# Two quarters' relays as SBUF transfers, an early dense product, and an earlier third tail in a recommendation tower

### What is the reference?

```python
# e: 26 embedding rows of 64 for each of 512 samples, gathered from 26 tables
x = layer_norm(dense_t @ Wd.T, gd, bd)                        # 512 x 128
y = layer_norm(jnp.einsum('bnd,ed->bne', sparse_t, Ws), gs, bs)
y = jnp.einsum('bne,pn->bep', y, Wsi)
y = layer_norm(y, gsi, bsi)
T = jnp.concatenate([x[:, None, :], jnp.swapaxes(y, 1, 2)], axis=1)   # 33 vectors of 128
Z = jnp.einsum('bnd,bmd->bnm', T, T)
Zflat = Z[:, TRIL_I, TRIL_J]                                  # 528 pairs
z = layer_norm(Zflat @ Wl.T, gl, bl)                          # 384 of 512 dimensions kept
h = jnp.concatenate([z, r_dense_t], axis=1)                   # 384 + 256
h = jnp.maximum(h @ W_top1 + b_top1, 0.0)                     # 512
h = jnp.maximum(h @ W_top2 + b_top2, 0.0)                     # 256
y = h @ W_top3
```

### What does the change do?

The cross products of the first two quarters go from `crossed` to `pairsT` by 20 transfers a quarter, SBUF to SBUF, each row 32 values long. VectorE then overlays the upper half in one instruction a quarter. `permute` and its copies remain for the third and the fourth quarter. `crossed` keeps two quarters. The dense part of the first layer is computed for three quarters at once, one of four output tiles in each of the steps 3 to 6, kept in SBUF with its bias and added by VectorE. The second layer's bias is added by VectorE for three quarters. The tails of the first two quarters start one step later than before, the third's one step earlier, at the end of a step. Products of zeros are placed otherwise in steps 2 to 7 and added at the end. Where a step has no new rows, `stage_m` goes first. The normed product `tx` is written in two halves.

```diff
+RELAYED = 2
+RELAYS = BLOCK * (LANES + 1)
-        WARM = {2: 1, 3: 1, 4: 1, 5: 3, 6: 3}
+        WARM = {2: 2, 4: 2, 5: 2, 6: 2, 7: 3}
+        DENSE1 = {3: 0, 4: 1, 5: 2, 6: 3}
-        LINK = 7
-        Z_STEP = 8
-        TOP1 = 9
-        TOP2 = 10
+        LINK = [FIRST[0] + 8, FIRST[1] + 8, FIRST[2] + 6]
+        MEANS = [FIRST[0] + 8, FIRST[1] + 8, FIRST[2] + 7]
+        Z_STEP = [FIRST[0] + 9, FIRST[1] + 9, FIRST[2] + 7]
+        TOP1 = [FIRST[0] + 10, FIRST[1] + 10, FIRST[2] + 8]
+        TOP2 = [FIRST[0] + 11, FIRST[1] + 11, FIRST[2] + 9]
...
             n = s - LAG_Z
-            if not 0 <= n < ALL or (UNITS[n].at + UNITS[n].size) % SIZE:
+            if not FIRST[RELAYED] <= n < ALL or (UNITS[n].at + UNITS[n].size) % SIZE:
...
+            for q in range(RELAYED):
+                sp.wait_ge(cross_copied, FIRST[q + 1])
+                for b4 in range(BLOCK):
+                    rows, cols = slice(PROJ * b4, PROJ * (b4 + 1)), slice(GROUPS * b4, GROUPS * (b4 + 1))
+                    sp.dma_start(pairsT[0:PROJ, q, LANE_Q, cols], crossed[rows, q, ONE, :]).then_inc(relaid[q], 16)
+                    for j in range(LANES):
+                        count = SLOTS if j == LANES - 1 else LANE_Q
+                        lo = 1 + LANE_Q * j
+                        sp.dma_start(pairsT[PROJ * j:PROJ * (j + 1), q, 0:count, cols],
+                                     crossed[rows, q, lo:lo + count, :]).then_inc(relaid[q], 16)
...
+            def overlay(q):
+                if q == 0:
+                    dve.wait_ge(upper_in, 16)
+                dve.wait_ge(relaid[q], 16 * RELAYS)
+                dve.copy_predicated(pairsT[:, q, 0:PAIR_TILES, :],
+                                    upper_sb[:, :, None].broadcast_to([P, PAIR_TILES, QB]),
+                                    pairsT[:, q, PAIR_TILES:LANE_Q, :]).then_inc(overlaid, 1)
...
+                q = quarter_at(s + 1, LINK)
+                if q is not None and q < RELAYED:
+                    overlay(q)
...
+            def first_dense(c):
+
+                if c == 0:
+                    pe.wait_ge(dense1_in, 16 * (1 + KD))
+                after(pe, dense1_ready, c)
+                for k in range(KD):
+                    mm = pe.matmul(pL[:, 0:LAST * QB], w1_sb[:, KZ + k, P * c:P * (c + 1)], dense_sb[:, k, 0:LAST * QB],
+                                   start=k == 0, stop=k == KD - 1)
+                mm.then_inc(dense1_made, 1)
...
+            def before_last(s):
+
+                if s == LINK[LAST - 1]:
+                    link(LAST - 1, -1, PAIR_TILES)
+                if s == Z_STEP[LAST - 1]:
+                    transpose_z(LAST - 1)
+                if s == TOP1[LAST - 1]:
+                    top1(LAST - 1, 0, K1)
+                if s == TOP2[LAST - 1]:
+                    top2(LAST - 1)
...
             def top2(q):
                 pe.wait_ge(h1_ready, q + 1)
-                top2_bias()
...
             def finish():
+                keep_warm(pZ, 1)
                 link(LAST, -1, PAIR_TILES)
                 pe.wait_ge(pW_free, LAST + 1)
                 top2_bias()
+                keep_warm(pX, 2)
                 transpose_z(LAST)
...
+            def sum_h1(q):
+                dve.wait_ge(top1_done, q + 1)
+                if q == 0:
+                    dve.wait_ge(dense1_ready, K1)
+                dve.tensor_tensor(h1_sum[:, :, :], pW[:, :].rearrange("p (c b) -> p c b", c=K1),
+                                  dense1[:, :, QB * q:QB * (q + 1)], ALU.add).then_inc(h1_summed, 1)
```

More of the change, by code:

```diff
@@ L157, in tower @@
         tx = sb("tx", [E, 2 * QB, CROSS])
-        crossed = sb("crossed", [P, QUARTERS, CROSS, GROUPS])
+        crossed = sb("crossed", [P, 2, CROSS, GROUPS])
         pairsT = sb("pairsT", [P, QUARTERS, SLOTS, QB])
@@ L185, in tower @@
         w2_sb = sb("w2_sb", [P, K1, H2])
-        b2_sb = sb("b2_sb", [1, H2])
+        b2_rep = sb("b2_rep", [P, H2])
         w3_rep = sb("w3_rep", [P, H2])
@@ L195, in tower @@
         hz = sb("hz", [P, KZ, QB])
+        dense1 = sb("dense1", [P, K1, (QUARTERS - 1) * QB])
+        h1_sum = sb("h1_sum", [P, K1, QB])
         h1 = sb("h1", [P, K1, QB])
+        h2_sum = sb("h2_sum", [QB, H2])
         h2 = sb("h2", [QB, 2, H2])
@@ L217, in tower @@
         upper_in = sem("upper_in")
+        dense1_in = sem("dense1_in")
         top_in = sem("top_in")
@@ L271, in tower @@
         upper_ready = sem("upper_ready")
+        relaid = [sem(f"relaid{q}") for q in range(RELAYED)]
+        overlaid = sem("overlaid")
         linked = sem("linked")
@@ L279, in tower @@
         hz_ready = sem("hz_ready")
+        dense1_made = sem("dense1_made")
+        dense1_ready = sem("dense1_ready")
         top1_done = sem("top1_done")
+        h1_summed = sem("h1_summed")
+        h2_summed = sem("h2_summed")
         h1_ready = sem("h1_ready")
@@ L328, in last_use, with quarter_at @@
             return max(n for n, u in enumerate(UNITS) if u.q == q and pair in [seg[0] for seg in u.segments()]) + 1
-        def quarter_at(s, offset):
-            return next((q for q in range(LAST) if s - FIRST[q] == offset), None)
+        def quarter_at(s, steps):
+            return steps.index(s) if s in steps else None
         def hz_bank(q, k):
             return pZ if q == LAST and k < HZ_ON_ACT else pL
[L336 to L340, removed]
         def part_columns(q, r, lo, hi):
@@ L389, in _ @@
             sp.dma_start(upper_sb[:, :], upper).then_inc(upper_in, 16)
+            sp.dma_start(b1_sb[:, :], b1).then_inc(dense1_in, 16)
+            for k in range(KZ, KTOP):
+                sp.dma_start(w1_sb[:, k, :], w1[:, k, :]).then_inc(dense1_in, 16)
             sp.wait_ge(gathered[3], landed(3))
-            sp.dma_start(b1_sb[:, :], b1).then_inc(top_in, 16)
             sp.dma_start(gl_sb[:, :], gl).then_inc(top_in, 16)
             sp.dma_start(bl_sb[:, :], bl).then_inc(top_in, 16)
-            for k in range(KTOP):
+            for k in range(KZ):
                 sp.dma_start(w1_sb[:, k, :], w1[:, k, :]).then_inc(top_in, 16)
-                if k == 2:
+                if k == 1:
                     sp.wait_ge(gathered[4], landed(4))
@@ L517, in permute @@
                 pe.wait_ge(cross_copied, crossed_by(part))
-                if part == 0:
-                    pe.wait_ge(sx_ready, 1)
-                after(pe, upper_ready, part)
+                after(pe, upper_ready, part - PARTS * RELAYED)
                 for b4 in range(BLOCK):
@@ L533, in link @@
                     after(pe, hz_ready, q)
-                    pe.wait_ge(upper_ready, PARTS * (q + 1))
+                    if q < RELAYED:
+                        pe.wait_ge(overlaid, q + 1)
+                    else:
+                        pe.wait_ge(upper_ready, PARTS * (q + 1 - RELAYED))
                     if q == 0:
+                        pe.wait_ge(sx_ready, 1)
                         pe.wait_ge(pW_free, 1)
+                        pe.wait_ge(dense1_ready, K1)
                         pe.wait_ge(wl_ready, PAIR_TILES)
@@ L549, in transpose_z, with last_dense @@
                 mm.then_inc(z_transposed, 1)
[L551 to L558, removed]
+            def first_dense(c):
[6 more added lines that the diff above has]
+                mm.then_inc(dense1_made, 1)
+            def last_dense():
+                pe.wait_ge(y2_ready, ALL)
+                for c in range(K1):
+                    for k in range(KD):
+                        pe.matmul(TOP1_BANKS[c], w1_sb[:, KZ + k, P * c:P * (c + 1)],
+                                  dense_sb[:, k, LAST * QB:BATCH], start=k == 0, stop=False,
+                                  skip_group_check=True)
             def top1(q, lo, hi):
                 pe.wait_ge(hz_ready, q + 1)
+                pe.wait_ge(pW_free, q + 1)
                 for c in range(lo, hi):
                     for k in range(KZ):
-                        mm = pe.matmul(top1_out(q, c), w1_sb[:, k, P * c:P * (c + 1)], hz[:, k, :],
-                                       start=False, stop=k == KZ - 1 and c == K1 - 1, skip_group_check=True)
+                        mm = pe.matmul(pW[:, QB * c:QB * (c + 1)], w1_sb[:, k, P * c:P * (c + 1)], hz[:, k, :],
+                                       start=c == 0 and k == 0, stop=k == KZ - 1 and c == K1 - 1, skip_group_check=True)
                 if hi == K1:
@@ L569, in top2_bias @@
             def top2_bias():
-                pe.matmul(pW[:, 0:H2], ones[0:1, :], b2_sb[:, :], start=True, stop=False)
+                pe.matmul(pW[:, 0:H2], ones[0:1, :], b2_rep[0:1, :], start=True, stop=False)
             def top2(q):
                 pe.wait_ge(h1_ready, q + 1)
-                top2_bias()
                 for k in range(K1):
-                    mm = pe.matmul(pW[:, 0:H2], h1[:, k, :], w2_sb[:, k, :], start=False, stop=k == K1 - 1)
+                    mm = pe.matmul(pW[:, 0:H2], h1[:, k, :], w2_sb[:, k, :], start=k == 0, stop=k == K1 - 1)
```

(100 more changed lines are left out.)

6 lines of the change are left out of this document (3 added, 3 removed).

### Where does the old version spend its time?

One profiled execution on the slowest core, in us unless ns is written; L12 is line 12 of the kernel. 1 busy time (PEld: TensorE's weight loads), 2 busy tenths in 40 slices (PEclk: granted clock), 3 DMA queues, 4 the chain that ended last, 5 costly groups with the idle time before them and its releaser, 6 DMA issues.

```text
span 186.5 us, 5487 instructions
## 1 busy us (share of the span) xinstructions
PE 162.6 (87%) x2205; PEld 110.9 (59%) x2205; DVE 128.8 (69%) x292; ACT 79.0 (42%) x219; POOL 105.1 (56%) x108
## 2 busy tenths in 40 slices
PE   6834787898599996999999999999999997988594
PEld 3523545365337563649796574879757395773193
DVE  4872847899556898769888887999888486420502
ACT  3111144274315376717559271765827156410100
POOL 2777778877778777777877887777770000000000
PEclk9996579999789999999999999999999999999859
DMA  4664165511111111111111111111110000000000
GB/s 106 177 206 137 27 190 165 146 28 27 30 25 28 25 28 25 30 26 27 32 30 26 23 32 21 33 27 26 32 21 11 0 4 5 4 2 0 0 0 0
DMA packets 7954, 8.30 MB, mean 44 GB/s; under 512 B 3998, under 2 KB 4697, under 8 KB 7929
## 3 DMA queue, kind: packets, MB, share of 16 engines
q0 software_dynamic: 3328, 3.41, 9.0%
q1 hardware_dynamic: 4457, 4.49, 8.0%
q10 hardware_dynamic: 144, 0.05, 0.1%
HBM read 7.94 MB, written 0.00 MB: 43 GB/s over the span
## 4 chain that ended last, share of the span: by engine, by line
PE 41%; POOL 18%; issue 15%; DVE 14%; ACT 8%; DMA 2%; DVEq 0%; ACTq 0%
POOL emb L360 18%; PE pL L540 7%; PE pL L410 4%; DVE y L941 4%; PE pT L472 3%; PE pX L524 3%; PE pM L484 3%; PE pW L576 3%; ACT sq L717 3%; PE pL L538 2%; PE pZ L511 2%; ACT h L757 2%; PE pA L496 2%; DVE prod L904 2%; PE pW L564 2%
## 5 line engine op out<-in xcount | busy, mean ns | idle before, releaser
L360 POOL DMA_INDIRECT emb<-in_tables,rows_sb x104 | 104.9, 1008 | 34.4 <-issue 31.4
L472 PE MATMUL pT<-gram,embT 128*128 128x128 f32 x104 | 20.1, 309 | 4.7 <-ACT embT L698 4.3
L704 ACT ACTIVATE std<-ss,eps 128x4 f32<-128x4 f32 (+1 forms) x32 | 9.3, 292 | 33.3 <-DVE ss L912 33.2
L951 DVE TENSOR_REDUCE ss<-sq 128x32 f32<-128x1024 f32 (+1 forms) x17 | 19.7, 1156 | 5.4 <-ACT sq L717 5.4
L941 DVE SCALAR_TENSOR_TENSOR y<-pA,gs_sb,shift 128x1024 f32<-128x1024 f32 (+1 forms) x17 | 20.6, 1213 | 3.0 <-PE pA L496 3.0
L472 PEld LDWEIGHTS pT<-gram,embT 128*128 128x128 f32 x104 | 15.5, 201 | 11.4 <-ACT embT L698 7.8
L484 PE MATMUL pM<-mix_sb,embs 128*128 128x192 f32 (+4 forms) x130 | 21.7, 311 | 0.0
L463 PE MATMUL pT<-eye_sb,emb 128*128 128x128 f32 x52 | 12.9, 314 | 9.6 <-DMA emb<-in_tables,rows_sb 9.2
L484 PEld LDWEIGHTS pM<-mix_sb,embs 128*128 128x128 f32 x130 | 20.4, 200 | 0.0
L966 DVE TENSOR_TENSOR tx<-y,rstd 128x1024 f32<-128x1024 f32 (+1 forms) x17 | 19.8, 1162 | 0.6
L463 PEld LDWEIGHTS pT<-eye_sb,emb 128*128 128x128 f32 x52 | 6.4, 155 | 22.5 <-DMA emb<-in_tables,rows_sb 12.8
(11 more groups left out here) (110 smaller groups left out, 211.5 us busy)
## 6 DMA issues: line engine op xcount, KB each, us to landing
emb<-in_tables,rows_sb POOLq DMA_INDIRECT x104, 2.4
w_sb<-in_w SPq DMA_DIRECT2D x5, 256.0 KB
wl_sb<-in_wl SPq DMA_DIRECT2D x4, 256.0 KB, 4.1
dense_sb<-in_dense SPq DMA_DIRECT2D x1, 512.0 KB, 3.4
w_sb<-in_w SPq DMA_DIRECT2D x1, 512.0 KB
fold_sb<-in_fold SPq DMA_DIRECT2D x1, 256.0 KB
wsi_sb<-in_wsi SPq DMA_DIRECT2D x1, 208.0 KB, 2.4
wd_sb<-in_wd SPq DMA_DIRECT2D x1, 128.0 KB, 3.7
```

The costliest lines, as they stand in the source:

```text
L360: pool.indirect_dma_start(emb[:, q, pair, D_SPARSE * half:D_SPARSE * (half + 1)], None, tables[:, :], bass.IndirectOffsetOnAxis(rows_sb[:, ...
L472: mm = pe.matmul(pT[:, 2 * P + P * k:2 * P + P * (k + 1)], embT[:, r % 2, P * k:P * (k + 1)], gram[:, :], start=True, stop=True)
L951: dve.tensor_reduce(ss2[:, n % 2, 0:w], sq2[:, n % 2, 0:w], AX.X, ALU.add).then_inc(summed2, 1)
```

### What were the times without the change?

| | before |
|---|---|
| time, median of 3 runs (lowest to highest) | 187.09 us (184.51 to 188.27) |
| the profiled execution's own time | 188.32 us |
| its span | 186.5 us |
| TensorE matmul busy | 162.6 us (87%) |
| VectorE busy | 128.8 us (69%) |
| GpSimd busy | 105.1 us (56%) |
| ScalarE busy | 79.0 us (42%) |
| mean granted TensorE clock | 0.945 |

### Did it help?

Slower: a run takes 4.3% more time than it did.

| | before | after |
|---|---|---|
| time, median (lowest to highest, runs) | 187.68 us (184.51 to 189.39, 4) | 194.22 us (192.93 to 196.15, 4) |
| ratio of after to before, 95% interval | | 1.043 (1.023 to 1.063) |
| span of the profiled execution | 186.5 us | 194.3 us |
| TensorE matmul busy | 162.6 us | 163.6 us |
| VectorE busy | 128.8 us | 132.9 us |

The kernel became slower by about 4%.

The account below looks back on a forecast made before the run. TensorE, full in its second half, was taken to bound the kernel until the gathers bind. Relays 5.6 + dense products 2 + biases 1.3 - zeros on the way 1.8 + end zeros 1.5 = 8.6 us off 187.1: 178.5 us, range 173 to 187.

Parts of the forecast that it names:

- its premise: Second half: TensorE, busy 10.00 of 10 us from 140 to 150, trails the gathers; less matmul time ends sooner until gathers bind.
- the relays: First two quarters: eight parts of relay matmuls leave TensorE, about 0.7 us each, 5.6 us gained in all.
- the dense products: Three quarters' tails lose 5.3 us each of dense products; 5.2 us return in steps 3 to 6; 2 us counted gained.
- the biases: Three bias products of 256 columns leave TensorE, about 0.4 us each, 1.3 us gained.
- two more products of zeros on the way: Two added products of zeros before the end cost TensorE 1.8 us, from 2.77 us for three.
- the third quarter's tail: Moved up, it was to give nothing of its own while TensorE is full.
- strongest rival: Relayed quarters: 4,352 packets each, estimated 22 us, VectorE waiting; 6 us stall a quarter gives about 190.5 us; slower: chance 0.14.
- The zeros at the end: Last 11.9 us of TensorE work, clock 0.84 and 0.75: zeros return 1.5 us of the 2.5 lost.

### Why was the prediction wrong?

The prediction was 178.5 us, faster; measured were 194.22 us, slower by 4.3% (2.3 to 6.3).

**The step that failed** is its premise: TensorE is full and behind the gathers, so matmul time taken from it brings the end nearer. With an estimated 6.6 us of matmuls (three quarters' dense products and biases) left out of the kernel before, and nothing put in their place, the kernel took 187.78 us against 188.00 (ratio 0.992 to 1.011). TensorE was full, but VectorE had little room at the same time. The kernel before from 76 to 140 us, first its window (us, busy us of matmuls, weight loads, VectorE, ScalarE and GpSimd with records, granted clock, DMA share, GB/s), then VectorE's waits (waiter, releaser, us in total, times, longest us; PE is TensorE, ACT is ScalarE):

```profile
76.00:140.00 64.00, 63.54 (x1013) 45.45 (x1015) 54.97 (x117) 35.10 (x103) 49.07 (x49) 1.00 0.13 28
```

```profile
DVE rstd L920 <- ACT std L704: 2.9, 8, 0.4
DVE prod L904 <- PE pT L472: 2.4, 4, 1.5
DVE ss L951 <- ACT sq L717: 1.7, 5, 0.3
DVE wstat L982 <- PE pL L540: 1.3, 2, 0.9
DVE wrstd L989 <- ACT wstd L744: 0.7, 2, 0.4
```

54.97 us of work and 9.0 us of waits fill VectorE's 64 us, and only 2.4 + 1.3 = 3.7 us of them are waits for TensorE. So little more than that was to be won from TensorE in this stretch; this is argued from the waits, and some of the 5.3 us for ScalarE may go back to TensorE too. The prediction counted 7.1 us: 5.6 for the relays, 2 for the dense products and 1.3 for the biases, less 1.8 for two more products of zeros on the way. Nor is VectorE shown to be the one limit: with 7.5 us of its work left out the kernel took 186.10 us against 188.00 (ratio 0.984 to 1.002). With both left out the kernel took 186.56 us, with runs from 182.21 to 189.39; in the trace, of a run of 187.10 us, it was 3.9 us ahead at the 12th unit, there TensorE waited 2.1 us for gathered rows, and at the 14th it was 1.2 us ahead. That TensorE, VectorE and the gathers go at nearly one pace fits these runs, but the spread of the last one leaves it open how much the gathers take. The Trainium skill, in "Perfetto Trace Analysis", section Identifying the Most-Contended Engine, says that matmul busy time is no good measure of how near TensorE is to its roofline, for which it takes the busy share of the weight loads among others, while for VectorE occupancy is a fair one. This case fits: matmuls are busy 63.54 us of 64, but weight loads 45.45 us, less than VectorE's 54.97, and no time was won from 6.6 us of matmuls less.

**The main cause of the slower time** is the third quarter's tail. The prediction priced its move at nothing, since TensorE was full; what it cost is time of VectorE. With the relays on TensorE in both, the kernel took 195.11 us (193.68 to 196.08) with that tail moved up and 189.63 us (189.43 to 191.52) with it in its old place, 5.5 us. The stretch between VectorE's 14th and 17th affine (its instruction that scales and shifts the norm of a unit, one a unit) took 28.36 us in the first of these and 22.07 us in the second. In the changed kernel it took 28.87 us, and 23.00 us with the tail put back (21.50 in the kernel before). The times of those two kernels alone would not show it: 194.22 us for the changed kernel, and 193.72 us with the tail put back, with runs between 190.71 and 197.14 us.

In the traces each engine's instructions come in the order of its program, and the tail was put between what the last units had to do. VectorE had no work for 4.49 us behind the pair layer, where it waited 0.68 us with the tail put back (4.28 us and nothing in the two kernels with the relays on TensorE), and it waited 3.42 us in front of its sum behind the first layer. The second wait is not the tail's alone. It is for 24 matmul records, which took 3.84 us at a granted clock of 0.75; with the tail alone put back they took 2.94 us at 1.00, and the wait was 0.90 us, but with relays and tail both put back they took 4.04 us at 0.71, and the wait was 2.47 us. How much of the loss is the clock's is not settled. With only the third quarter's two layers back in their old places the stretch took 24.60 us, so by the traces those account for some 4.3 of the 5.9 us; the times, 193.14 us (191.25 to 195.61) against 194.22, do not show it. The trace of the kernel before had the last strip of rows read at 148.49 us; after, it was at 156.14.

**Relays as transfers.** The relays and the dense products did leave TensorE (its busy time from 76 to 140 us fell from 63.54 to 55.24) and became idle time, so the 5.6 us that the relays were to win were not won. The prediction's strongest rival was that VectorE waits for the transfers, whose 4,352 packets a quarter would take 22 us at the gathers' 81 ns each, and it took 6 us of waiting a quarter as its example. It had the right object and the wrong price: an added packet took an estimated 13 ns, and what takes long are 20 issues a quarter at some 0.65 us and 1.94 us for the last transfer, 15.5 us from the last copy to the overlay. VectorE had other work for most of that, and its wait was 0.7 and 1.6 us in the profiled execution. What the wait sets off is more: TensorE idle for 2.5 us before the second quarter's pair layer, the granted clock at 0.85 from 120 to 130 us, and that layer's first products at 1.98 and 1.91 us instead of 1.12 and 1.02. At the 14th affine the transfers had cost 1.1 to 1.4 us in two pairs of traces, and 2.3 to 2.5 us at the 12th; in another trace, of a run of 195.61 us in which the first wait was 2.9 us, over 4 us at the 14th. By the times their size stays open. With the third tail in its old place, the median was 189.63 us with the relays on TensorE and 193.72 us with the transfers, whose runs go from 190.71 to 197.14; with the moved tail the transfers added nothing that can be measured (195.11 without, 194.22 with them). Why the two costs do not add in the times is not settled. The Trainium skill, in "Perfetto Trace Analysis", section What "DMA-bound" means, says that a solid row of DMA slices on the issuing engine's sequencer is descriptor generation and not the moving of data. The trace fits: a quarter's issues fill 13.5 us, and one took a median of 0.616 us for 4 KB and 0.611 us for 32 and 36 KB.

**The rest.** The early dense product was counted as 2 us gained and the biases as 1.3. With relays and third tail both put back, the rest of the change took 189.63 us against 188.52 for the kernel before, and was behind it by 1.4 us at the 12th affine, 2.9 at the 14th and 1.7 at the 15th. It moves work to VectorE: a sum of 0.68 us and one of 0.41 us for each of three quarters, and the normed product in two halves, 21.0 us where it was 19.8. For two quarters and 14 units that makes an estimated 2 x 1.09 + 14 x 0.07 = 3.2 us, of the size of what was lost; that this is the cause was not tried by itself.

**The zeros at the end** were forecast rightly, and gave a little more. From the last pair layer to the end the kernel took 15.47 us instead of 17.72, 2.2 us less by the traces where 1.5 were forecast, with the granted clock at 1.00 instead of 0.84 and 0.75. The four other kernels with these zeros that were traced took 15.00 to 15.97 us there. They could not carry the rest.

### What carries over to other kernels?

Before counting an engine's saved time as a gain, look at the other engines in the same stretch: add up the busy time of the next-busiest one and its waits, and take its waits for the first engine as about the most that can be won. A block of work that is moved up in an engine's program can delay everything behind it, so ask what the next unit needs from that engine, and whether the sum or copy after the block stands in front of another engine's urgent work. Small transfers in a row cost their issues: count the issues times the time of one in the trace before the packets.

### What did the runs show of the hardware?

An issue of a transfer by SyncE's queue took about 0.61 us whether it moved 4 KB or 32 KB (medians 0.616 us over 8 of 4 KB, 0.611 us over 32 of 32 and 36 KB), and SBUF-to-SBUF rows of 128 bytes went at 26 ns a packet on average with the loads in the same queue. By the difference from the same queue in the kernel before, an added packet took an estimated 13 ns.

TensorE idle times of 2.5 and 2.6 us behind a late transfer were followed by pair-layer records at about half speed (1.98 and 1.85 us for two that took 1.09 to 1.12 us elsewhere), with a granted clock of 0.85 from 120 to 130 us in the one trace and 0.83 from 80 to 90 us in the other. The same 24 records of the first layer took 2.94 us at a granted clock of 1.00 and 3.84 us at 0.75. With the dense products left out, the profiled execution had 0.83 from 150 to 160 us, where the kernel before had 1.00. That was its longest run (189.69 us), and over the whole span its other three had 0.936 to 0.954, as the kernel before had on that chip, so no run shows that taking work from TensorE costs clock.
